# A fused attention and mixture-of-experts layer: the second stage's matmuls put in another order, with the lead scores in pairs

## The chip, the cores and the metric

The kernel runs on one core of a Trainium2 chip. The metric is the device time of one execution in microseconds (us), the lower the better. The five engines of the core that appear below are PE (TensorE, matmuls; its weight loads are listed apart as PEld), DVE (VectorE), ACT (ScalarE), POOL (GpSimd) and SP (SyncE, which issues the DMAs).

## What is computed

Eight sequences (batches) of 512 tokens with 128 features go through one transformer layer: a modulated layer norm, attention with a relative position term and a linear attention beside it, a residual, a second norm, and a layer of 32 small experts with one shared expert.

```python
h = layernorm(x) * (1 + ca) + sa
q, k, v = heads(h @ Wq.T + bq), heads(h @ Wk.T + bk), heads(h @ Wv.T + bv)   # 16 heads of 8
scores = (q @ k.T + q . rel_emb[clip(i - j)]) / sqrt(8)
local = softmax(scores) @ v
sigma = elu(q) + 1
linear = (sigma @ M) / (sigma @ z + 1e-6)
x = x + ga * ((gate * local + (1 - gate) * linear) @ Wo.T + bo)
h = layernorm(x) * (1 + cb) + sb
s = sigmoid(h @ gate_w.T)          # best 4 of 8 groups, best 8 experts, weights normalised, times 2.5
routed = sum_e combine_e * ((silu(h @ w_gate_e.T) * (h @ w_up_e.T)) @ w_down_e.T)
shared = (silu(h @ sh_gate.T) * (h @ sh_up.T)) @ sh_down.T
x = x + gb * (routed + shared)
```

## The kernel before

The engines run programs of their own, written out by hand, and meet in semaphores: a `wait_ge(sem, n)` holds the engine that has it, and all that is queued behind it on that engine. The eight batches go through a software pipeline with two stages for each batch b. Batches 1 to 6 are a hardware loop (`Fori(1, B - 1)`) on every engine; batch 0 before it and batch 7 behind it are written out.

- `attend(b)`, the first stage: 64 groups of full scores (PE), their exponentials (ACT) and the products with the values (PE). Between them PE, ACT and DVE prepare batch b+1 (norm, projections, linear attention).
- `after_attend(b)`, the second stage, is a list of slots, `SLOTS` of them, in which three kinds of work are interleaved on PE, ACT, DVE and POOL. First the tail of batch b: the context is turned (L1180), divided and combined with the linear part (`combine_heads`), turned, multiplied by Wo (L1189), turned, added to x (`residual`), normed, turned, routed (L1202), and DVE chooses the experts (`rank_groups`, `choose_experts`, `weigh_experts`). The tables `PE_AT`, `ACT_AT` and `DVE_AT` say at which step each goes; slot k has the steps 3k, 3k+1 and 3k+2. Second the experts of batch b-1, one block of two experts in a slot from slot `FIRST_BLOCK` on, 17 blocks (the last is the shared expert): gate (three matmuls into bank 4), up (three into bank 5), spread (the routing weights of the two experts over their rows, bank 6), down (bank 7, two blocks later). ACT takes the silu of the gate and copies the spread out, DVE multiplies (L794), POOL weighs (L459). Third the lead scores of batch b+1: 32 units u (`lead_scores`, called leads below), each two content matmuls (L1033) and four relative ones (L1042) into one of two bank pairs, banks 0 and 1 or 2 and 3; DVE takes the maximum of each (`lead_maxima`, L779). They give the number subtracted before the exponential. `LEADS` says how many units go into each slot.
- Behind the last lead the maxima are turned (`turn_col_max`, L1051), negated on DVE, and go through two DMAs, one behind the other, into `qst`; `attend(b+1)` waits for these (`max_in`).

A lead may only write its bank pair when DVE has read the unit two before (`group_maxima`). In a slot PE does one lead, then gate, the second lead, up, spread and down, with the steps between. The turned context lies in banks 4 to 7, where the expert blocks write, so block 0 comes in slot 1, behind the first three leads and the turned `comb`.

Two stretches have no expert blocks: the leads of batch 0 ahead of the first `attend` (called the prelude below), 32 calls of `lead_scores` in a row, and the second stage of batch 0. Behind the loop, the second stage of batch 7 has no leads, and `feed_last` runs the experts of batch 7 alone.

A matmul in fp32 is two records in the trace; `two_part_product` is three matmuls with fp32r operands.

Of the kernel before, what the change touches and what calls it, by code (L numbers as in the profile page):

```python
# [81 lines left out]
def build(nc, a, out):  # L82
    ctx = ExitStack()
    with ctx:
# [194 lines left out]
        PE_AT = dict(context=1, comb=4, attn=5, attn_turn=7, h2=13, route=16)  # L279
        ACT_AT = dict(comb=4, attn=5, h2=13, route=16)  # L280
        DVE_AT = dict(comb=1, hand=3, residual=7, norm=10, rank=17, choose=20, weigh=23)
# [3 lines left out]
        LEADS = [3, 3] + [2] * 13  # L285
# [4 lines left out]
        FIRST_BLOCK = 1  # L290
        SECOND_NORM = 4
# [120 lines left out]
        def _(pool):  # L412
# [67 lines left out]
            def one_batch(b, feed):  # L480
                first_norm(b + 1)
                query_copies(b + 1)
                content_operands(b + 1)
                rel_operands(b + 1)
                for k in range(SLOTS):
                    if k == SECOND_NORM:
                        second_norm(b)
                    if feed and 2 <= k < BLK + 2:
                        weigh_block(b - 1, k - 2)
# [4 lines left out]
            for k in range(SLOTS):  # L494
                if k == SECOND_NORM:
                    second_norm(B - 1)
                if 2 <= k < BLK + 2:
                    weigh_block(B - 2, k - 2)
# [136 lines left out]
        def _(dve):  # L635
# [182 lines left out]
            def after_attend(b, feed, maxima_next):  # L818
# [8 lines left out]
                def combine_heads():  # L827

                    dve.wait_ge(ctx_turned, b + 1)
                    local = ps[:, 4:8, :].rearrange("p n (h m) -> p (n h) m", m=32)  # L830
                    link(dve.reciprocal(den_inv[:], local[:, :, HD]))
                    link(dve.tensor_scalar(den_inv[:], den_inv[:], gate[:], None, ALU.mult))
                    link(dve.tensor_tensor(comb.rearrange("p n (h d) -> p (n h) d", d=HD), local[:, :, 0:HD],
                                           den_inv[:].unsqueeze(2).broadcast_to([P, KB * H, HD]), ALU.mult))
                    dve.tensor_tensor(comb, comb, linear[:], ALU.add).then_inc(comb_done, 1)
# [133 lines left out]
        def _(pe):  # L969
# [44 lines left out]
            def lead_scores(b, u):  # L1014
                if u % (NL // N_OPS) == 0:
                    part = u // (NL // N_OPS)
                    pe.wait_ge(content_ready, ONE + N_OPS * b + part + 1)
                    pe.nop(nofuse=True)
                    pe.wait_ge(rel_ready, ONE + N_OPS * b + part + 1)
                    pe.nop(nofuse=True)  # L1020
                if u == 0:
                    pe.wait_ge(exps, ONE + KB * NG * b)
                    pe.nop(nofuse=True)
                elif u == 1:
                    pe.wait_ge(linear_halves, ONE + 2 * (b + 1))
                    pe.nop(nofuse=True)
                else:
                    pe.wait_ge(group_maxima, NL * b + u - NPAIR + 1)
                    pe.nop(nofuse=True)
                pair = 2 * (u % NPAIR)  # L1030
                for s in range(2):
                    rows = slice(SLOT * s, SLOT * (s + 1))
                    pe.matmul(bank[pair + s],  # L1033
                              content_op[rows, 2 * u:2 * u + 2].rearrange("p c a i -> p (c a i)"),
                              k_pc[rows, 0, :], start=True, stop=False, tile_position=(SLOT * s, 0),
                              skip_group_check=True)
                for c in range(2):
                    j = 2 * u + c
                    t0 = S - 1 - HD * j
                    for s in range(2):  # L1040
                        rows = slice(SLOT * s, SLOT * (s + 1))
                        last = pe.matmul(ps[SLOT * c:SLOT * (c + 1), pair + s, :],  # L1042
                                         rel_op[rows, j].rearrange("p a i -> p (a i)"),
                                         rel_lead[rows, t0:t0 + S], start=False, stop=True,
                                         tile_position=(SLOT * s, SLOT * c), skip_group_check=True)
                last.then_inc(scores_a, 1)
# [112 lines left out]
            def after_attend(b, feed, maxima_next):  # L1159
# [14 lines left out]
                def steps(h):  # L1174
                    if h == PE_AT["context"]:
                        pe.wait_ge(ctx_copied_a, 2 * b + 2)
                        pe.wait_ge(ctx_copied_v, 2 * b + 2)
                        for n in range(KB):
                            for c in range(4):
                                last = pe.transpose(cut(bank[4 + n], c), cut(ctx_t[:, c, :], n), ident[:])  # L1180
# [25 lines left out]
                for k in range(SLOTS):  # L1206
# [3 lines left out]
                    for u in leads[:1]:  # L1210
                        lead_scores(b + 1, u)
# [3 lines left out]
                    for u in leads[1:2]:  # L1215
                        lead_scores(b + 1, u)
                    if feed and 0 <= n <= BLK:
                        up_block(b - 1, n)
                    for u in leads[2:]:
                        lead_scores(b + 1, u)  # L1220
                    if feed and 0 <= n < BLK:
                        spread_block(b - 1, n, *tail_reader(k))
                    steps(3 * k + 2)
                    if feed and 2 <= n < BLK + 2:
                        down_block(b - 1, n - 2)
                    if maxima_next and k == TURN_AT:
# [35 lines left out]
            for u in range(NL):  # L1262
                lead_scores(0, u)
# [77 lines left out]
```

## Time and profile before

| | |
|---|---|
| median of 3 runs | 1387.42 us (1384.71 to 1393.13) |
| the profiled execution | 1389.6 us, of which its span 1387.8 us |
| PE busy | 1185.0 us (85%) |
| DVE busy | 742.3 us (53%) |
| ACT busy | 560.0 us (40%) |
| POOL busy | 352.8 us (25%) |
| granted TensorE clock, mean | 0.946 of full speed |

The span runs from the first instruction to the last. Busy PE counts a matmul from its start to its modelled end, and neighbours overlap, so what a matmul costs is read from start to start. The granted clock is 1.00 at 2.4 GHz and 0.50 at 1.2 GHz.

### The profile page before, as it was taken

Reading aid. Unit: us, or ns where it says so; the run is one execution under the profiler, and the core shown is the slowest. Engines: PE = TensorE matmul, PEld = TensorE weight load, DVE = VectorE, ACT = ScalarE, POOL = GpSimd, SP = SyncE. Lnnn points to the kernel's source line nnn. Section 1 sums busy time; section 2 is a strip of 40 time slices with the busy share of each in tenths; the row PEclk is TensorE's granted clock in tenths of the full one; section 3 lists DMA queues with packets and bytes.
Section 4 is the critical chain, followed back from the end, with each engine's and each line's share of the span. In section 5 each row is a group of like instructions: output and inputs, shape, how many; then the busy total and the mean of one; then the engine's idle time right before and its main releaser. Section 6 shows DMA issues by size and latency. Waiting matters only on the chain. (4 is left out here: it accounts for less than half of the span.)

```text
span 1387.8 us, 36495 instructions
## 1 busy us (share of the span) xinstructions
PE 1185.0 (85%) x14724; PEld 675.6 (49%) x14724; DVE 742.3 (53%) x1320; ACT 560.0 (40%) x916; POOL 352.8 (25%) x236
## 2 busy tenths in 40 slices
PE   2187976898889889898899988898898988998898
PEld 1124731673357533674347633575336733575454
DVE  7894568337834377245853378343862467402422
ACT  1103620653246432563336532464325622364443
POOL 5800500222224022151223222240220512200433
PEclk9999985899989999999999999999998999999999
DMA  5320221122002210022101220022100221000000
GB/s 161 91 74 25 68 72 51 27 65 80 30 19 67 46 70 9 20 67 67 56 2 34 71 77 26 19 67 48 67 10 19 68 78 45 10 3 9 1 9 8
DMA packets 51561, 63.61 MB, mean 46 GB/s; under 512 B 17200, under 2 KB 46768, under 8 KB 47152
## 3 DMA queue, kind: packets, MB, share of 16 engines
q1 hardware_dynamic: 51392, 61.16, 14.7%
q8 instruction: 130, 2.13, 0.6%
q14 instruction: 39, 0.32, 0.1%
HBM read 42.14 MB, written 19.01 MB: 44 GB/s over the span
## 5 line engine op out<-in xcount | busy, mean ns | idle before, releaser
L543 ACT ACTIVATE probs<-ps 128x512 f32<-128x512 f32 x512 | 294.1, 598 | 240.2 <-PE ps L1070 211.7
L779 DVE TENSOR_REDUCE col_max<-ps 128x2 bf16<-128x1024 f32 x256 | 308.8, 1227 | 119.4 <-PE ps L1042 117.8
L459 POOL TENSOR_TENSOR probs<-probs,spread 128x512 f32<-128x512 f32 x128 | 164.1, 1282 | 645.8 <-DVE probs L794 531.5
L1070 PE MATMUL ps<-qrel,rel 128*128 128x32 bf16 x5120 | 210.5, 194 | 0.0
L1070 PEld LDWEIGHTS ps<-qrel,rel 128*128 128x128 bf16 x5120 | 181.6, 102 | 0.0
L559 ACT ACTIVATE probs<-ps 128x512 f32<-128x512 f32 x136 | 81.3, 598 | 211.4 <-PE ps L1120 211.3
L1063 PE MATMUL ps<-qst,kst 128*128 128x64 bf16 x2560 | 137.0, 200 | 33.9 <-issue 17.7
L1086 PE MATMUL ps<-probs,v_ones 128*32 128x256 f32 x2048 | 158.6, 390 | 2.5 <-ACT probs L543 1.5
L1033 PE MATMUL ps<-k_pc,content_op 64*128 64x512 bf16 x512 | 115.7, 445 | 49.6 <-DVE col_max L779 46.5
L1063 PEld LDWEIGHTS ps<-qst,kst 128*128 128x128 bf16 x2560 | 104.3, 102 | 94.2 <-issue 78.1
L1153 PE MATMUL ps<-probs,wd 128*128 128x512 f32 x272 | 148.9, 639 | 0.0
L794 DVE TENSOR_TENSOR probs<-ps,probs 128x512 f32<-128x512 f32 x136 | 93.2, 685 | 78.9 <-PE ps L1120 66.0
L565 ACT COPY spread<-ps 128x512 f32<-128x512 f32 x128 | 75.2, 587 | 148.7 <-PE ps L1141 145.3
L1042 PE MATMUL ps<-rel_lead,rel_op 64*64 64x512 bf16 x1024 | 121.3, 464 | 0.0
L1033 PEld LDWEIGHTS ps<-k_pc,content_op 64*128 64x128 bf16 x512 | 27.3, 95 | 178.2 <-issue 178.2
L923 DVE COPY probs<-ps 128x512 f32<-128x512 f32 x16 | 10.3, 686 | 145.9 <-PE ps L1086 145.9
L1118 PE MATMUL ps<-h_hi,wg_lo 128*128 128x512 f32 x136 | 80.8, 594 | 0.9 <-issue 0.9
L1063 PEld LDWEIGHTS ps<-qst,kst_far 128*128 128x128 bf16 x1536 | 52.7, 98 | 38.0 <-ACT probs L543 28.3
L446 POOL TENSOR_TENSOR rel_op<-lead,ownb 128x1024 bf16<-128x1024 bf16 x32 | 63.5, 2014 | 28.0 <-DMA lead<-q_lead_rows 28.0
L1118 PE MATMUL ps<-h_hi,wu_lo 128*128 128x512 f32 x136 | 65.8, 484 | 4.4 <-DVE probs L794 3.6
L436 POOL TENSOR_TENSOR content_op<-q_pc,ownb 128x1024 bf16<-128x1024 bf16 x32 | 66.4, 2107 | 0.0
L1042 PEld LDWEIGHTS ps<-rel_lead,rel_op 64*64 64x64 bf16 x1024 | 30.5, 109 | 73.0 <-issue 73.0
(166 smaller groups left out, 1329.3 us busy)
## 6 DMA issues: line engine op xcount, KB each, us to landing
qst<-q_pieces SPq DMA_DIRECT2D x96, 64.0 KB
qrel<-q_pieces SPq DMA_DIRECT2D x32, 192.0 KB
qrel<-q_pieces SPq DMA_DIRECT2D x32, 128.0 KB
q_pieces<-q_pc SPq DMA_DIRECT2D x8, 384.0 KB, 3.0
k_pieces<-k_pc SPq DMA_DIRECT2D x8, 384.0 KB, 2.5
q_pieces<-q_even SPq DMA_DIRECT2D x8, 384.0 KB, 3.6
q_pieces<-q_odd SPq DMA_DIRECT2D x8, 384.0 KB, 4.2
k_pieces<-far_pc SPq DMA_DIRECT2D x8, 384.0 KB, 4.9
```

The source lines that it names most:

```text
L459: pool.tensor_tensor(inner[:, n % NINNER, :], gated[:, n % NGATED, :], spread[:, n % NSPREAD, :], ALU.mult).then_inc(inner_done, 1)
L543: act.activation(probs[:, u % 2, :, q0:q0 + QG], bank[n % NT].rearrange("p (h q) -> p h q", q=QG), ACT.Exp, scale=SCORE_SCALE).then_inc(ex ...
L559: act.activation(silu_g[:, n % 2, :], bank[4], ACT.Silu).then_inc(silu_done, 1)
L779: dve.tensor_reduce(col_max[:, :, u], ps[:, pair:pair + 2, :], AX_X, ALU.max).then_inc(group_maxima, 1)
L794: dve.tensor_tensor(gated[:, n % NGATED, :], bank[5], silu_g[:, n % 2, :], ALU.mult).then_inc(gated_done, 1)
L1033: pe.matmul(bank[pair + s], content_op[rows, 2 * u:2 * u + 2].rearrange("p c a i -> p (c a i)"), k_pc[rows, 0, :], start=True, stop=False, ...
L1042: last = pe.matmul(ps[SLOT * c:SLOT * (c + 1), pair + s, :], rel_op[rows, j].rearrange("p a i -> p (a i)"), rel_lead[rows, t0:t0 + S], sta ...
L1063: last = pe.matmul(dst.rearrange("p (s a q) -> p a s q", s=2, a=HP)[:, hp], cut(keys[:, hp, :], kb), qst[:, :, hp, QG * g:QG * (g + 1)], s ...
L1070: last = pe.matmul(by_query[:, :, j:j + 2], rel[:, t0:t0 + P], qrel[:, :, q0:q0 + 2], start=False, stop=(j == QG - 2), skip_group_check=True)
L1086: last = pe.matmul(ps[32 * j:32 * (j + 1), 4 + c, QU * half:QU * (half + 1)], v_ones[:, kb, 4 * c + j, :], probs[:, u % 2, 4 * c + j, :], ...
L1118: pe.matmul(dst, w_lo, h2_hi[:], start=True, stop=False)
L1153: pe.matmul(bank[7], wd[:, n, :], src, start=(n == 0), stop=(n == BLK)).then_inc(down_mm, 1)
```

## The change

The second stage's slots get another order, and three things move with it. The two leads of a slot are issued in one call: the content matmuls of both units, then the relative matmuls of both. Gate, up, spread and down of a block follow each other without a lead between. The turned context goes to banks 0 to 3, the lead banks, so that expert blocks can start in slot 0; the first lead waits for `comb_done` instead. The tables follow: leads two to a slot in slots 1 to 16, 18 slots instead of 19, the tail's steps earlier or later by some. The prelude's leads are paired too.

```diff
-        PE_AT = dict(context=1, comb=4, attn=5, attn_turn=7, h2=13, route=16)
-        ACT_AT = dict(comb=4, attn=5, h2=13, route=16)
-        DVE_AT = dict(comb=1, hand=3, residual=7, norm=10, rank=17, choose=20, weigh=23)
+        PE_AT = dict(context=0, comb=4, attn=5, attn_turn=7, h2=11, route=13)
+        ACT_AT = dict(comb=4, attn=5, h2=11, route=13)
+        DVE_AT = dict(comb=0, hand=2, residual=7, norm=10, rank=14, choose=20, weigh=26)
...
-        LEADS = [3, 3] + [2] * 13
+        LEADS = [0] + [2] * 16
...
-        FIRST_BLOCK = 1
-        SECOND_NORM = 4
+        FIRST_BLOCK = 0
+        SECOND_NORM = 2
...
-                    if feed and 2 <= k < BLK + 2:
-                        weigh_block(b - 1, k - 2)
+                    if feed and k < BLK:
+                        weigh_block(b - 1, k)
...
-                    local = ps[:, 4:8, :].rearrange("p n (h m) -> p (n h) m", m=32)
+                    local = ps[:, 0:4, :].rearrange("p n (h m) -> p (n h) m", m=32)
...
-            def lead_scores(b, u):
...
+            def lead_scores(b, us):
+                for u in us:
...
+                    if u == 0:
+                        pe.wait_ge(exps, ONE + KB * NG * b)
+                        pe.nop(nofuse=True)
+                        pe.wait_ge(comb_done, ONE + b)
+                        pe.nop(nofuse=True)
+                    elif u == 1:
+                        pe.wait_ge(linear_halves, ONE + 2 * (b + 1))
+                        pe.nop(nofuse=True)
+                    else:
+                        pe.wait_ge(group_maxima, NL * b + u - NPAIR + 1)
+                        pe.nop(nofuse=True)
+                    pair = 2 * (u % NPAIR)
                     for s in range(2):
                         rows = slice(SLOT * s, SLOT * (s + 1))
+                        pe.matmul(bank[pair + s],
+                                  content_op[rows, 2 * u:2 * u + 2].rearrange("p c a i -> p (c a i)"),
+                                  k_pc[rows, 0, :], start=True, stop=False, tile_position=(SLOT * s, 0),
+                                  skip_group_check=True)
+                for u in us:
+                    pair = 2 * (u % NPAIR)
...
+                            last = pe.matmul(ps[SLOT * c:SLOT * (c + 1), pair + s, :],
...
+                    last.then_inc(scores_a, 1)
...
+                        if maxima_next:
+                            pe.nop(nofuse=True)
+                            pe.wait_ge(linear_halves, ONE + 2 * (b + 2))
                         for n in range(KB):
                             for c in range(4):
-                                last = pe.transpose(cut(bank[4 + n], c), cut(ctx_t[:, c, :], n), ident[:])
+                                last = pe.transpose(cut(bank[n], c), cut(ctx_t[:, c, :], n), ident[:])
...
-                    for u in leads[:1]:
-                        lead_scores(b + 1, u)
+                    lead_scores(b + 1, leads)
                     steps(3 * k + 1)
                     if feed and 0 <= n <= BLK:
                         gate_block(b - 1, n)
-                    for u in leads[1:2]:
-                        lead_scores(b + 1, u)
-                    if feed and 0 <= n <= BLK:
                         up_block(b - 1, n)
-                    for u in leads[2:]:
-                        lead_scores(b + 1, u)
                     if feed and 0 <= n < BLK:
                         spread_block(b - 1, n, *tail_reader(k))
-                    steps(3 * k + 2)
                     if feed and 2 <= n < BLK + 2:
                         down_block(b - 1, n - 2)
+                    steps(3 * k + 2)
...
-            for u in range(NL):
-                lead_scores(0, u)
+            for u in range(0, NL, NPAIR):
+                lead_scores(0, range(u, u + NPAIR))
```

The program has the same matmuls before and after. In the three places that follow, the names `h_hi` and `h_lo` are the two parts of the normed input, `content_op` and `rel_op` the stationary operands of the leads, `probs` the buffer that holds the tail's tiles. The after kernel's lines 1036, 1047, 1123 to 1125, 1146 and 1158 are the lines 1033, 1042, 1118 to 1120, 1141 and 1153 of before.

First PE in one slot of the loop with neither step nor wait of the tail, before, from the first lead to down:

```order
L1033 MATMUL ps<-k_pc,content_op 128x512 x2
L1042 MATMUL ps<-rel_lead,rel_op 64x512 x4
L1124 REGISTER_ALU
L1118 MATMUL ps<-h_hi,wg_lo 128x512
L1119 MATMUL ps<-h_lo,wg_hi 128x512
L1120 MATMUL ps<-h_hi,wg_hi 128x512
L1028 REGISTER_ALU
L1033 MATMUL ps<-k_pc,content_op 128x512 x2
L1042 MATMUL ps<-rel_lead,rel_op 64x512 x4
L1118 MATMUL ps<-h_hi,wu_lo 128x512
L1119 MATMUL ps<-h_lo,wu_hi 128x512
L1120 MATMUL ps<-h_hi,wu_hi 128x512
```

and the same slot after:

```order
L1036 MATMUL ps<-k_pc,content_op 128x512 x2
L1031 REGISTER_ALU
L1036 MATMUL ps<-k_pc,content_op 128x512 x2
L1047 MATMUL ps<-rel_lead,rel_op 64x512 x8
L1129 REGISTER_ALU
L1123 MATMUL ps<-h_hi,wg_lo 128x512
L1124 MATMUL ps<-h_lo,wg_hi 128x512
L1125 MATMUL ps<-h_hi,wg_hi 128x512
L1123 MATMUL ps<-h_hi,wu_lo 128x512
L1124 MATMUL ps<-h_lo,wu_hi 128x512
L1125 MATMUL ps<-h_hi,wu_hi 128x512
```

The second lead has moved up to the first, its content matmuls ahead of the first lead's relative ones, and gate and up stand in a row. Spread and down follow in both.

Second PE in the prelude, with the semaphores that it waits for, before, the third and the fourth lead:

```order
L1033 MATMUL ps<-k_pc,content_op 128x512 [waits group_maxima]
L1033 MATMUL ps<-k_pc,content_op 128x512
L1042 MATMUL ps<-rel_lead,rel_op 64x512 x4
L1033 MATMUL ps<-k_pc,content_op 128x512 [waits group_maxima]
L1033 MATMUL ps<-k_pc,content_op 128x512
L1042 MATMUL ps<-rel_lead,rel_op 64x512 x4
```

and after:

```order
L1036 MATMUL ps<-k_pc,content_op 128x512 [waits group_maxima]
L1036 MATMUL ps<-k_pc,content_op 128x512
L1036 MATMUL ps<-k_pc,content_op 128x512 [waits group_maxima]
L1036 MATMUL ps<-k_pc,content_op 128x512
L1047 MATMUL ps<-rel_lead,rel_op 64x512 x8
```

The second wait, for the maximum of the unit before this pair, now stands ahead of the relative matmuls of the first unit, where it stood behind them.

Third PE at the start of the second stage in the loop, before:

```order
L1033 MATMUL ps<-k_pc,content_op 128x512 x2
L1042 MATMUL ps<-rel_lead,rel_op 64x512 x4
L1176 REGISTER_ALU
L1180 MATMUL ps<-ident,probs 128x128 x16
L1025 ISA
L1033 MATMUL ps<-k_pc,content_op 128x512 x2
L1042 MATMUL ps<-rel_lead,rel_op 64x512 x4
L1033 MATMUL ps<-k_pc,content_op 128x512 x2
```

and after:

```order
L1188 MATMUL ps<-ident,probs 128x128 [waits linear_halves]
L1188 MATMUL ps<-ident,probs 128x128 x15
L1123 MATMUL ps<-h_hi,wg_lo 128x512 [waits h2_split]
L1124 MATMUL ps<-h_lo,wg_hi 128x512
L1125 MATMUL ps<-h_hi,wg_hi 128x512
L1123 MATMUL ps<-h_hi,wu_lo 128x512
L1124 MATMUL ps<-h_lo,wu_hi 128x512
L1125 MATMUL ps<-h_hi,wu_hi 128x512
L1146 MATMUL ps<-combine_t,sel 64x512 [waits combine_t_done]
L1146 MATMUL ps<-combine_t,sel 64x512
```

The sixteen turns of the context come first, and the gate, up and spread of block 0 stand where leads stood; the first lead follows them.

## Rows read from the trace of the kernel before

**Rows 1.** Windows, turned context to next full scores; columns busy time (count), PEclk, DMA share:

```profile
309.97:405.88 95.91, 81.86 (x402) 36.53 (x402) 65.98 (x120) 28.19 (x43) 21.44 (x17) 0.96 0.17 48
470.44:570.59 100.15, 86.22 (x402) 37.80 (x402) 66.12 (x119) 28.20 (x43) 21.38 (x17) 0.91 0.16 46
...
sum 483.92, PE 413.85 PEld 183.10 DVE 330.26 ACT 140.95 POOL 107.16; mean PE 82.77 PEld 36.62 DVE 66.05 ACT 28.19 POOL 21.43
...
1115.99:1208.91 92.92, 82.34 (x401) 36.32 (x402) 65.29 (x117) 26.90 (x42) 21.46 (x17) 0.96 0.16 46
1267.16:1334.31 67.15, 57.00 (x215) 32.75 (x215) 28.06 (x83) 26.77 (x42) 21.55 (x17) 0.95 0.01 4
```

**Rows 2.** Timeline of PE, a loop slot; columns start, length, engine, line, what:

```profile
537.37 0.39 PE L1033 MATMUL ps<-k_pc,content_op 64*128 64x512 bf16 x2
537.69 0.41 PE L1042 MATMUL ps<-rel_lead,rel_op 64*64 64x512 bf16 x4
538.03 0.50 PE L1118 MATMUL ps<-h_hi,wg_lo 128*128 128x512 f32 x1
538.13 0.19 PEld L1119 LDWEIGHTS ps<-h_lo,wg_hi 128*128 128x128 f32 x1
538.36 0.40 PE L1119 MATMUL ps<-h_lo,wg_hi 128*128 128x512 f32 x1
...
538.92 0.39 PE L1033 MATMUL ps<-k_pc,content_op 64*128 64x512 bf16 x2
...
541.87 0.39 PE L1033 MATMUL ps<-k_pc,content_op 64*128 64x512 bf16 x2
```

**Rows 3.** Timeline of PE, a slot without leads, the end of gate to spread:

```profile
555.74 0.39 PE L1120 MATMUL ps<-h_hi,wg_hi 128*128 128x512 f32 x1
...
555.97 0.40 PE L1118 MATMUL ps<-h_hi,wu_lo 128*128 128x512 f32 x1
...
556.75 0.41 PE L1141 MATMUL ps<-combine_t,sel 96*64 96x512 bf16 x2
```

**Rows 4.** Timeline of PE, steps of the tail (batch 2, then batch 7):

```profile
484.57 1.10 PE L1189 MATMUL ps<-probs,wo 128*128 128x512 f32 x2 [0.77 <-ACT spread L565]
...
490.86 0.41 PE L1141 MATMUL ps<-combine_t,sel 96*64 96x512 bf16 x2 [1.23 <-DVE x L841]
...
504.45 1.08 PE L1202 MATMUL ps<-w_router,probs 128*128 128x32 f32 x8
...
1267.16 1.94 PE L1180 MATMUL ps<-ident,probs 128*128 128x128 f32 x16 [1.50 <-DVE probs L923]
...
1271.49 1.12 PE L977 MATMUL ps<-ident,probs 128*128 128x128 f32 x4 [2.39 <-DVE probs L835]
```

**Rows 5.** Timeline of DVE, ranking and choosing and the leads behind each:

```profile
508.76 0.28 DVE L848 TENSOR_TENSOR biased<-score,b_router 128x128 f32<-128x128 f32 x1
...
513.08 2.36 DVE L779 TENSOR_REDUCE col_max<-ps 128x2 bf16<-128x1024 f32 x2
...
515.95 0.17 DVE L871 TENSOR_SCALAR group_mask<-group_left 128x32 f32<-128x32 f32 x1
...
519.34 2.36 DVE L779 TENSOR_REDUCE col_max<-ps 128x2 bf16<-128x1024 f32 x2
```

**Rows 6.** Timeline of PE, ends of the second stages of batches 0 and 2:

```profile
242.02 0.29 PE L1051 MATMUL ps<-identb,col_max 128*64 128x128 bf16 x1 [1.43 <-DVE col_max L779]
...
246.77 0.61 PE L1063 MATMUL ps<-qst,kst 128*128 128x64 bf16 x8 [3.88 <-DMA qst<-max_rows_by_slot]
...
570.59 0.40 PE L1063 MATMUL ps<-qst,kst 128*128 128x64 bf16 x8 [3.42 <-issue]
```

**Rows 7.** Timeline of DVE and PE in the prelude, one pair of leads:

```profile
71.24 2.37 DVE L779 TENSOR_REDUCE col_max<-ps 128x2 bf16<-128x1024 f32 x2 [0.25 <-PE ps L1042]
...
72.61 0.61 PE L1033 MATMUL ps<-k_pc,content_op 64*128 64x512 bf16 x2 [0.30 <-DVE col_max L779]
...
73.85 2.37 DVE L779 TENSOR_REDUCE col_max<-ps 128x2 bf16<-128x1024 f32 x2 [0.25 <-PE ps L1042]
```

More of the change, by code:

```diff
@@ L496, in _ @@
                     second_norm(B - 1)
-                if 2 <= k < BLK + 2:
-                    weigh_block(B - 2, k - 2)
+                if k < BLK:
+                    weigh_block(B - 2, k)
             for n in range(BLK):
@@ L1011, in linear_half @@
                 last.then_inc(linear_mm, 1)
-            def lead_scores(b, u):
[L1015 to L1039, printed above, removed]
@@ new lines, in lead_scores @@
+            def lead_scores(b, us):
+                for u in us:
+                    if u % (NL // N_OPS) == 0:
+                        part = u // (NL // N_OPS)
+                        pe.wait_ge(content_ready, ONE + N_OPS * b + part + 1)
+                        pe.nop(nofuse=True)
+                        pe.wait_ge(rel_ready, ONE + N_OPS * b + part + 1)
+                        pe.nop(nofuse=True)
[9 more added lines that the diff above has]
+                        pe.wait_ge(group_maxima, NL * b + u - NPAIR + 1)
+                        pe.nop(nofuse=True)
+                    pair = 2 * (u % NPAIR)
@@ L1040, in lead_scores @@
                     for s in range(2):
                         rows = slice(SLOT * s, SLOT * (s + 1))
[L1042 to L1046, printed above, removed]
+                        pe.matmul(bank[pair + s],
+                                  content_op[rows, 2 * u:2 * u + 2].rearrange("p c a i -> p (c a i)"),
+                                  k_pc[rows, 0, :], start=True, stop=False, tile_position=(SLOT * s, 0),
+                                  skip_group_check=True)
@@ new lines, in lead_scores @@
+                for u in us:
+                    pair = 2 * (u % NPAIR)
+                    for c in range(2):
+                        j = 2 * u + c
+                        t0 = S - 1 - HD * j
+                        for s in range(2):
+                            rows = slice(SLOT * s, SLOT * (s + 1))
+                            last = pe.matmul(ps[SLOT * c:SLOT * (c + 1), pair + s, :],
+                                             rel_op[rows, j].rearrange("p a i -> p (a i)"),
+                                             rel_lead[rows, t0:t0 + S], start=False, stop=True,
+                                             tile_position=(SLOT * s, SLOT * c), skip_group_check=True)
+                    last.then_inc(scores_a, 1)
@@ L1177, in steps @@
                         pe.wait_ge(ctx_copied_v, 2 * b + 2)
+                        if maxima_next:
+                            pe.nop(nofuse=True)
+                            pe.wait_ge(linear_halves, ONE + 2 * (b + 2))
                         for n in range(KB):
                             for c in range(4):
-                                last = pe.transpose(cut(bank[4 + n], c), cut(ctx_t[:, c, :], n), ident[:])
+                                last = pe.transpose(cut(bank[n], c), cut(ctx_t[:, c, :], n), ident[:])
                         last.then_inc(ctx_turned, 1)
```

## The prediction

> **What bounds the kernel now.** I read the windows first, one per second stage [rows 1]. Five turns of the loop take 483.92 us from the turned context to the next full scores, 96.8 each; the loop's last turn, which does not branch back, takes 92.92. PE is busy 82 of these, DVE 66, ACT 28, POOL 21: PE sets the pace, and DVE, two thirds busy, can make it wait. The granted clock is 0.96 in the first row and 0.91 in the second. Span times clock gives 92.1 and 91.1: the stages differ in the clock and little else, and some 4.8 us of the mean are lost to it.
>
> The timeline shows what PE's time goes into. An undisturbed slot lasts 541.87 - 537.37 = 4.50 us without a gap [rows 2]. Content to relative takes 0.32, relative to gate 0.34, gate's first to second matmul 0.33, all of gate 0.89. Where matmuls of one kind stand in a row a step of 512 columns costs less: 0.23 from gate's last matmul to up's first, and 0.32 again from up to spread, since 1.01 - 3 x 0.23 = 0.32 [rows 3]. So each change of kind costs about 0.1 us, and a slot has eight of them.
>
> Then the waits. In the prelude DVE is the bound: two maxima in 2.37, a gap of 0.24, 2.61 from pair to pair [rows 7].
>
> **The slot, part by part.** Gate and up in a row: 0.33 + 0.23 + 1.01 = 1.57 instead of 2 x 0.89, 0.21 saved. A pair of leads was 2 x (0.32 + 0.34) = 1.32. Now the first content pair keeps its 0.32 and the second adds one step, the same for the relative ones: 0.32 + 0.23 + 0.34 + 0.23 = 1.12, 0.20 saved. The trace has no two content pairs in a row. From below a pair costs 1.10 (no gap at all: a step falls to about 0.22), from above 1.32, as if each unit paid the change of kind. I take 1.12, since the step inside gate is the nearest row. The slot comes to 4.50 - 0.41 = 4.09, of which spread and down keep 4.50 - 1.32 - 1.78 = 1.40.
>
> Here a rule speaks against the change. The trace shows the load of gate's second weights at 538.13, while its first matmul streams through the same 128 rows until 538.36 [rows 2]. The Trainium skill ("TensorE: Matmul & The Clock Gate", Part 3, The mechanism) has it that a weight load overlaps a running matmul only when it is for another row group. Both content pairs use the same two row groups, so by that rule the pair stays near 1.32 and the slot at 4.29; by the row it is 4.09. The row is of full-height weights and not of half-height ones.
>
> **The loop's stage, laid out from the turned context at 0.** The sixteen turns last to 1.9; block 0's gate, up and spread, which stood behind three leads and now need none, follow to 3.8. The first lead waits for comb: 1271.49 - 1267.16 = 4.33 [rows 4]. Then slots 1 to 4: 4 x 4.09, less slot 1's missing down (1.06), plus the tail's steps on PE, three sets of turns at some 0.55 (half of the 1.12 at 1271.49, which ran at the lower clock: sixteen take 1.94), attention 1.1, route 1.0, together 3.7; plus its waits, which the order does not remove: the spread copy 0.8, the residual 1.2 [rows 4], the second norm an estimated 0.5. Slot 4 ends at 4.3 + 16.4 - 1.1 + 3.7 + 2.5 = 25.8.
>
> From there DVE decides for six slots. Ranking takes 513.08 - 508.76 = 4.3, choosing 519.34 - 515.95 = 3.4 [rows 5]; weighing I set at 3.4 too. Each now stands behind a pair's maxima and the block's product (0.7), and the next pair but one waits for the pair behind it (2.4). Ranking runs from 26.0 to 30.3, the pair's maxima to 32.7; PE, through with slot 5 and the first content pair at 30.2, waits 2.6. Slot 6 ends at 36.7 and slot 7 at 40.8. Choosing ends at 40.1, the maxima behind it at 42.5: a wait of 1.4; slots 8 and 9 end at 46.5 and 50.6. Weighing ends at 49.9, the maxima at 52.3: 1.4 again. Slot 10 ends at 56.3. Five slots of 4.09 run clear to 76.7, because DVE needs only 2.4 + 0.7 = 3.1 of each. Slot 16 has no spread, and its down joins the next: 1.12 + 1.57 + 1.9 = 4.6 brings the maxima's turn to 81.3. The last down, its scaling and the output's turn (2.9, the steps of before) end at 84.2.
>
> Behind that PE stands still for 3.4 at the loop's edge [rows 6], so the next scores start at 87.6. What these must wait for, the maxima through DVE and two DMAs, took 246.77 - 242.02 = 4.75 [rows 6] and is there at 86.1. In the kernel before four slots of blocks lay over it; now the loop's edge does, with 1.5 to spare. Should that cover go, 2 us a turn appear. The last turn has no edge and waits for it: 86.1.
>
> To this comes the clock. Behind the wait of 2.39 for comb four turns took 1.12, at the lower level [rows 4]; that wait is down to 0.5. The wait of 2.6 behind ranking is as long as the old one, so I expect one fall there, and now and then one behind the shorter two: 2.5 us a turn instead of 4.8. That makes 90.1 against 96.8, 6.7 less, five times: 33.5. The last turn: 88.7 against 92.9, 4.2. Batch 7's stage (67.15 at a clock of 0.95 [rows 1]) has no leads: block 0 fills 1.9 of the 2.39, a further block ahead of the second norm's turn some 1.4, and the clock may give back 2.4: 5.7. Together 43.4 gained.
>
> **What it costs where no expert block stands between.** In the prelude a lead's relative matmuls used to run while DVE took the other unit's maximum. Now both stand behind the second wait. DVE ends a pair; 0.14 later (72.61 less the end of the first maximum, 71.24 + 1.23) PE starts the second content pair; 1.24 after that, at these rows' pace, DVE gets the first relative result [rows 7]. The gap is 1.38 instead of 0.24: 1.13 a pair, 15 times, and 0.4 for the first pair: 17.3. All of it is on the path: behind the maxima DVE cuts the table on which the first full scores wait. The rows' matmuls last as long as at the lower level, and with more waiting I see no reason for them to be faster; were they, it would be about 10.
>
> Batch 0's stage pays the same where DVE has no tail work behind a pair: 12 of 16 pairs, 13.6, and 0.7 because the first lead no longer runs ahead of the context: 14.3. Together 31.6.
>
> **The sum.** 1389.6 - 43.4 + 31.6 = 1377.8 by the profiled execution's own time. That execution is 2.2 above the median of 1387.4, so I predict 1376.
>
> **Rivals.**
>
> The units of a pair do not overlap. A pair then costs 1.32, and 16 x 0.20 x 6 = 19 us of the gain are missing: 1395, slower than before, for the prelude's 31.6 is paid in any case. It decides from a pair of 1.24 on, where the gain is gone (11.8 / 96 = 0.12 a pair). For it: each change between the leads' two kinds shows the 0.1, and no row shows two units in a row. Against it: gate to gate. By the skill's rule above it would come out so.
>
> The clock holds. If PE keeps the upper level through the wait behind ranking, as it did in most of the stages behind waits of 1.7, the 2.5 a turn stay away, six times: 1361. Against it: the wait is 2.6, and one of 2.39 was followed by slow turns.
>
> The maxima's DMAs come out. If the edge's 3.4 is no cover (the engine waiting there for something that moves with it), some 2 us a turn appear: 1388, no change. Against it: the row at 570.59 shows no engine and no DMA as the releaser.
>
> That the change does not do what it says I leave out: the order shows it.
>
> **How the numbers follow.** My forecast has 0.46, with its own range 1366 to 1386; no overlap 0.17 (1395); the clock holds 0.20 (1361); the DMAs come out 0.07 (1388); something else 0.10. About 1% is what a measurement of this kernel can tell from no change: faster is below 1373.5, slower above 1401.3. Faster: a third of the forecast's share 0.16, the clock nearly all 0.19, of the rest 0.05, in all 0.40. Slower: a fifth of no overlap and a quarter of the rest, 0.06. The same: 0.54. The range 1358 to 1395 leaves out the lower end of the clock's case, the upper half of no overlap's and part of the rest, under 2 in 10.
>
> **What would show it.** Right: late slots of 4.1 us, a pair of leads from first content to gate in 1.1, block 0 directly behind the turned context, the prelude's pairs 3.7 apart instead of 2.6, a wait of some 2.6 on the maxima in the slot behind ranking, and loop stages of about 90. Wrong: slots of 4.3; stages of 87 or 94; the prelude's first full scores less than 12 us later than before; or a wait on the maxima's DMA at the start of a loop turn.

## The result and the profile after

The changed kernel takes 1351.99 us (median of 4 runs, 1350.57 to 1353.67) against 1386.07 of the kernel before beside it (1382.26 to 1393.13): a ratio of 0.975 (0.972 to 0.978). The forecast was 1376, with 1358 as the lower end: the direction was right, the gain three times as large as forecast. The profiled execution took 1353.67 us, its span 1351.9, both some 36 less than before.

The windows view of the changed kernel shows where it went: three turns of the loop (batches 3 to 5) from turned context to next full scores and the sum of all five that branch back, then batch 0's stage, the loop's last turn, and batch 7's stage up to the first gate of `feed_last`.

```profile
640.61:726.61 86.00, 74.53 (x407) 34.47 (x408) 66.10 (x118) 27.73 (x43) 21.41 (x17) 1.00 0.18 53
791.66:877.94 86.28, 75.80 (x407) 35.13 (x408) 65.27 (x120) 27.73 (x43) 21.38 (x17) 0.97 0.18 53
942.66:1028.63 85.97, 75.84 (x407) 35.23 (x408) 65.12 (x118) 27.73 (x43) 21.39 (x17) 0.98 0.18 53
sum 430.65, PE 375.25 PEld 173.75 DVE 328.96 ACT 138.66 POOL 106.99; mean PE 75.05 PEld 34.75 DVE 65.79 ACT 27.73 POOL 21.40
...
198.93:276.68 77.75, 42.77 (x236) 13.33 (x236) 51.81 (x102) 5.56 (x7) 1.01 (x1) 0.58 0.19 54
1093.08:1177.83 84.75, 75.83 (x407) 35.23 (x407) 65.13 (x118) 26.45 (x42) 21.39 (x17) 0.98 0.18 50
...
1237.38:1298.15 60.77, 53.80 (x214) 30.64 (x215) 28.12 (x83) 26.51 (x42) 21.55 (x17) 1.00 0.02 5
```

Against [rows 1]: five turns take 430.65 instead of 483.92, 86.1 each instead of 96.8; the last 84.75 instead of 92.92, batch 7's stage 60.77 instead of 67.15. Together 67.8 gained. PE is busy 75 of a turn instead of 83, DVE 66 as before. And in the changed kernel the length of a turn does not follow the clock: 86.28 at 0.97, 85.97 at 0.98, 86.00 at 1.00. Batch 0's stage takes 77.75 instead of 64.61. The windows view of the kernel before shows that stage and the shortest of its turns that branch back:

```profile
182.16:246.77 64.61, 41.98 (x230) 14.21 (x230) 51.52 (x102) 5.57 (x7) 1.01 (x1) 0.61 0.23 65
...
634.93:730.20 95.27, 81.08 (x402) 35.84 (x402) 66.11 (x120) 28.20 (x43) 21.46 (x17) 0.97 0.17 48
```

With 95.27 at 0.97 and 100.15 at 0.91 [rows 1], the turns of the kernel before did follow the clock.

The timeline of DVE and PE in the prelude shows the other loss; columns are start, length, engine, line, what, and in brackets the idle time ahead with its releaser:

```profile
72.83 2.36 DVE L779 TENSOR_REDUCE col_max<-ps 128x2 bf16<-128x1024 f32 x2 [1.38 <-PE ps L1047]
74.20 0.61 PE L1036 MATMUL ps<-k_pc,content_op 64*128 64x512 bf16 x2 [1.00 <-DVE col_max L779]
75.33 0.61 PE L1036 MATMUL ps<-k_pc,content_op 64*128 64x512 bf16 x2 [0.52 <-DVE col_max L779]
...
76.57 2.36 DVE L779 TENSOR_REDUCE col_max<-ps 128x2 bf16<-128x1024 f32 x2 [1.38 <-PE ps L1047]
...
127.71 0.28 PE L1056 MATMUL ps<-identb,col_max 128*64 128x128 bf16 x1 [2.13 <-DVE col_max L779]
```

DVE's gap is 1.38 instead of 0.24 [rows 7], from pair to pair 3.74 instead of 2.61. The maxima's turn at the prelude's end comes at 127.71. In the kernel before it came at 110.33, 17.4 earlier:

```profile
110.33 0.28 PE L1051 MATMUL ps<-identb,col_max 128*64 128x128 bf16 x1 [1.43 <-DVE col_max L779]
```

The timeline of PE: the waits of one turn of the loop (batch 3), then a slot without a wait and the next scores of the same turn, then the end of the last turn:

```profile
645.06 0.61 PE L1036 MATMUL ps<-k_pc,content_op 64*128 64x512 bf16 x4 [0.76 <-DVE probs L835]
...
671.78 0.39 PE L1036 MATMUL ps<-k_pc,content_op 64*128 64x512 bf16 x2 [1.39 <-DVE col_max L779]
672.91 0.39 PE L1036 MATMUL ps<-k_pc,content_op 64*128 64x512 bf16 x2 [0.74 <-DVE col_max L779]
...
681.32 0.39 PE L1036 MATMUL ps<-k_pc,content_op 64*128 64x512 bf16 x2 [0.41 <-DVE col_max L779]
682.45 0.39 PE L1036 MATMUL ps<-k_pc,content_op 64*128 64x512 bf16 x2 [0.74 <-DVE col_max L779]
...
690.83 0.39 PE L1036 MATMUL ps<-k_pc,content_op 64*128 64x512 bf16 x2 [0.38 <-DVE col_max L779]
...
699.89 0.60 PE L1036 MATMUL ps<-k_pc,content_op 64*128 64x512 bf16 x4
...
700.98 0.50 PE L1123 MATMUL ps<-h_hi,wg_lo 128*128 128x512 f32 x1
...
703.96 0.60 PE L1036 MATMUL ps<-k_pc,content_op 64*128 64x512 bf16 x4
...
726.61 0.60 PE L1068 MATMUL ps<-qst,kst 128*128 128x64 bf16 x8 [3.30 <-issue]
...
1173.13 0.24 PE L1056 MATMUL ps<-identb,col_max 128*64 128x128 bf16 x1
...
1177.83 0.41 PE L1068 MATMUL ps<-qst,kst 128*128 128x64 bf16 x8 [1.97 <-DMA qst<-max_rows_by_slot]
```

The free slot lasts 703.96 - 699.89 = 4.07 (4.50 in [rows 2]), the pair 700.98 - 699.89 = 1.09 instead of 1.32. The wait for comb, 2.51 in the loop's turns before and 2.39 in [rows 4], is 0.76. Behind ranking PE waits twice, 1.39 and 0.74, with a content pair between, and twice behind choosing; behind weighing it is the same again. I call the slots from ranking to weighing (5 to 10) held by DVE, slots 11 to 16 free.

### The profile page after: what moved, and what is told of

Its sections match the earlier page's. It is cut to its first block and busy times, and to the rows that moved or that the text cites. A ratio compares the mean times of both kernels' runs of the same rounds, so it can differ in the third digit from the quotient of the medians.

```text
span 1351.9 us, 36517 instructions
## 1 busy us (share of the span) xinstructions
PE 1133.5 (84%) x14724; PEld 661.6 (49%) x14724; DVE 736.6 (54%) x1320; ACT 559.6 (41%) x916; POOL 351.4 (26%) x236
## 5 line engine op out<-in xcount | busy, mean ns | idle before, releaser
L779 DVE TENSOR_REDUCE col_max<-ps 128x2 bf16<-128x1024 f32 x256 | 302.3, 1226 | 107.8 <-PE ps L1047 106.2
L559 ACT ACTIVATE probs<-ps 128x512 f32<-128x512 f32 x136 | 81.3, 598 | 276.5 <-PE ps L1125 275.6
L1036 PE MATMUL ps<-k_pc,content_op 64*128 64x512 bf16 x512 | 98.2, 431 | 76.6 <-DVE col_max L779 67.2
L1036 PEld LDWEIGHTS ps<-k_pc,content_op 64*128 64x128 bf16 x512 | 22.2, 95 | 185.4 <-issue 185.2
L565 ACT COPY spread<-ps 128x512 f32<-128x512 f32 x128 | 74.9, 585 | 65.4 <-PE ps L1146 65.4
L1047 PE MATMUL ps<-rel_lead,rel_op 64*64 64x512 bf16 x1024 | 94.9, 451 | 0.0
L1123 PE MATMUL ps<-h_hi,wg_lo 128*128 128x512 f32 x136 | 75.8, 557 | 0.9 <-issue 0.9
L1068 PE MATMUL ps<-qst,kst_far 128*128 128x64 bf16 x1536 | 65.8, 195 | 0.6
L719 DVE CAST q_pc<-q_t 128x512 bf16<-128x512 f32 x8 | 3.4, 428 | 111.4 <-ACT q_t L518 111.4
```

The costliest lines, as they stand in the source:

```text
L559: act.activation(silu_g[:, n % 2, :], bank[4], ACT.Silu).then_inc(silu_done, 1)
L779: dve.tensor_reduce(col_max[:, :, u], ps[:, pair:pair + 2, :], AX_X, ALU.max).then_inc(group_maxima, 1)
L1036: pe.matmul(bank[pair + s], content_op[rows, 2 * u:2 * u + 2].rearrange("p c a i -> p (c a i)"), k_pc[rows, 0, :], start=True, stop=False, ...
L1047: last = pe.matmul(ps[SLOT * c:SLOT * (c + 1), pair + s, :], rel_op[rows, j].rearrange("p a i -> p (a i)"), rel_lead[rows, t0:t0 + S], sta ...
L1068: last = pe.matmul(dst.rearrange("p (s a q) -> p a s q", s=2, a=HP)[:, hp], cut(keys[:, hp, :], kb), qst[:, :, hp, QG * g:QG * (g + 1)], s ...
L1123: pe.matmul(dst, w_lo, h2_hi[:], start=True, stop=False)
```

## The experiments

Turns below are from turned context to next full scores in the run's profiled execution; 86.1 is the changed kernel's.

**Single leads where no blocks stand.** In the prelude `lead_scores(0, [u])` for each u, and in the second stage:

```diff
-                    lead_scores(b + 1, leads)
+                    if feed:
+                        lead_scores(b + 1, leads)
+                    else:
+                        for u in leads:
+                            lead_scores(b + 1, [u])
```

> The units of a lead pair go back to one after the other where no expert blocks stand between them: in the prelude and in batch 0's stage; the loop stays as in the changed kernel. Theory (the pairs cost the alternation with DVE there, 17.4 us in the prelude and 13.1 in batch 0's stage as the two traces differ): turn of the maxima back at about 110.3, batch 0's stage 64.6 to 65.5, time 1352 - 17.4 - 13.1 = 1322 (1319 to 1327). Rival (the losses come from elsewhere: the prelude from the context's banks or the wait for comb, batch 0's stage from the new positions of the tail): the prelude comes back, the stage keeps 8 us or more of its 13, time 1330 or more.

Measured: 1328.69 us (1323.97 to 1328.86), 0.957 of before (0.954 to 0.960). The maxima's turn is back at 110.85. Batch 0's stage, windows view:

```profile
182.70:248.07 65.37, 42.21 (x235) 14.02 (x236) 51.83 (x102) 5.57 (x7) 1.01 (x1) 0.60 0.23 65
```

Both losses are the pairing's: 65.37 is within 0.8 of before. That stage scatters between runs with the same code there, 75.3 to 77.8 with pairs, 65.4 and, in a run below, 67.7 without. In the profiled executions the span falls by 29.7, near the 30.5 expected. The medians differ by 23.3, 1.7 beyond the range expected, for three of the five runs took 5 us longer than the other two, at a granted clock of 0.948 against 0.954 and 0.957.

This run, whose loop is that of the changed kernel, also tells of the clock. It fell behind ranking in all six turns. Five of them take what they take in the changed kernel (86.1 to 86.3, the last 84.7). In one, where the lower level lasted some 6 us instead of 4, the turn is 1.3 longer:

```profile
461.59:549.02 87.43, 77.14 (x408) 35.37 (x408) 65.12 (x118) 27.77 (x43) 21.41 (x17) 0.95 0.18 52
```

**Units one after the other in the loop, still ahead of gate.** The inverse condition: single calls if `feed`, the pair otherwise.

> In the loop the two leads of a slot stand still ahead of gate, but one whole unit after the other. Theory (a second unit in a row saves 0.2 us of kind changes): slots of 4.27 to 4.30 instead of 4.07 where DVE does not hold PE, 11 or so of 17 a turn, so 2.0 to 2.5 a turn and 12 to 15 us in all: 1364 to 1367. Rival (where DVE holds PE the pair costs what it saves, since its second unit stands behind the later maximum, so that pairing is worth little): loop turns within 0.8 us of 86.1, time 1352 to 1357, though the free slots are 4.27.

Measured: 1352.13 us (1348.09 to 1353.46), 0.974 (0.971 to 0.976), the time of the changed kernel. Timeline of PE, behind ranking and two free slots:

```profile
671.61 0.39 PE L1036 MATMUL ps<-k_pc,content_op 64*128 64x512 bf16 x2 [1.16 <-DVE col_max L779]
...
672.74 0.39 PE L1036 MATMUL ps<-k_pc,content_op 64*128 64x512 bf16 x2 [0.40 <-DVE col_max L779]
...
698.57 0.39 PE L1036 MATMUL ps<-k_pc,content_op 64*128 64x512 bf16 x2
...
702.88 0.39 PE L1036 MATMUL ps<-k_pc,content_op 64*128 64x512 bf16 x2
```

The free slot is 4.31, so a pair does save 0.24. But the second wait is 0.40 instead of 0.74 and there is none behind choosing: slot 11 begins 53.8 after the turned context instead of 55.2, so the held slots run 1.4 us faster without pairs, the six free ones 6 x 0.24 = 1.4 slower. The rival's reading holds: in the loop pairing is worth nothing.

**Pairs in the free slots alone.** Prelude single, and `if feed and 11 <= k` in the diff above.

> The leads stand one unit after the other wherever DVE sets the pace (the prelude, batch 0's stage, the loop's slots 1 to 10) and as pairs in the loop's slots 11 to 16 alone. Theory (a pair costs the second wait of 0.74 in the slots that DVE holds and saves 0.24 in the free ones, and with all pairs or none the two cancel): slots 11 to 16 at 4.07, started some 1.2 us earlier than in the changed kernel, turns of 84.7 to 85.2 instead of 86.1, time 6 to 8 us under the kernel with pairs in the whole loop and single units where no blocks stand: 1317 to 1322. Rival (the ends of the turn are held by something else, the maxima's transfer behind the loop's edge): turns of 86, time 1324 to 1329.

Measured: 1319.79 us (1313.12 to 1322.38), 0.950 (0.947 to 0.952): the theory, and the fastest kernel of this study, 2.4% under the changed one. Windows view, two turns:

```profile
313.44:398.13 84.69, 76.39 (x408) 35.64 (x408) 65.20 (x119) 27.77 (x43) 21.43 (x17) 1.00 0.18 54
...
611.40:697.46 86.06, 77.86 (x408) 36.41 (x408) 65.29 (x118) 27.77 (x43) 21.40 (x17) 0.97 0.18 53
```

Three turns that branch back take 84.5 to 84.8. The other two, in which the clock fell behind ranking, take 86.06 and 86.39: here, where PE waits less behind it, a fall does cost some 1.5.

**Gate between the leads again.**

```diff
-                    lead_scores(b + 1, leads)
+                    lead_scores(b + 1, leads[:1] if feed else leads)
                     steps(3 * k + 1)
                     if feed and 0 <= n <= BLK:
                         gate_block(b - 1, n)
+                    if feed and len(leads):
+                        lead_scores(b + 1, leads[1:])
+                    if feed and 0 <= n <= BLK:
                         up_block(b - 1, n)
```

> In the loop gate stands between the two leads of a slot and up behind the second, as in the kernel before; all the rest is as in the changed kernel. Theory (only the slots that DVE does not hold pay for the six changes of kind; in the others PE waits less): free slots 4.50 instead of 4.07, six or seven of them a turn, the slots before ranking a little later, so 2.5 to 4 us a turn and 15 to 24 in all: 1367 to 1376. Rival one (the slot's saving counts in every slot, as the prediction's sum by slots suggests): 0.41 x 16 = 6.6 a turn, 39 in all: 1391. Rival two (DVE sets the turn's length, the order within a slot is worth nothing): within 3 us of 1352.

Measured: 1370.92 us (1369.66 to 1373.47), 0.988 (0.985 to 0.990): 19 more than the changed kernel, as the theory has it. Timeline of PE, a free slot, then windows of three turns:

```profile
701.60 0.39 PE L1036 MATMUL ps<-k_pc,content_op 64*128 64x512 bf16 x2
...
706.10 0.39 PE L1036 MATMUL ps<-k_pc,content_op 64*128 64x512 bf16 x2
```

```profile
sum 267.86, PE 242.85 PEld 105.96 DVE 200.35 ACT 83.51 POOL 64.53; mean PE 80.95 PEld 35.32 DVE 66.78 ACT 27.84 POOL 21.51
```

A free slot is 4.50 again, 0.43 more. Were that paid in all sixteen slots, a turn would grow by 6.9; it grows by 89.3 - 86.1 = 3.2, of which six free slots give 2.6. Half of a slot's saving counts.

**Blocks from slot 1.** `FIRST_BLOCK = 1`, nothing else.

> The expert blocks start in slot 1 instead of slot 0, as in the kernel before; so PE waits bare for comb (some 2.7 us instead of 0.76), and one more slot of blocks stands behind the last lead. Theory (block 0 in the wait saves its own 1.9 us and the step at the end, and now and then the clock's fall): turns 2 to 5 us longer than 86.1, of which the clock has less than 1.5: 1364 to 1382. Rival (the end of a turn is held by the maxima's transfer and by the loop's edge, under which a further slot finds room): turns less than 1.5 us longer, under 1361.

Measured: 1379.90 us (1376.21 to 1384.65), 0.993 (0.991 to 0.995): 28 more, at the upper end. Timeline of PE, the wait for comb in one turn, and the windows view of that turn:

```profile
653.05 0.61 PE L1036 MATMUL ps<-k_pc,content_op 64*128 64x512 bf16 x4 [2.48 <-DVE probs L835]
```

```profile
648.61:737.99 89.38, 74.75 (x408) 34.56 (x408) 65.31 (x119) 28.05 (x43) 21.33 (x17) 1.00 0.17 51
```

The clock stays at 1.00 behind a bare wait of 2.48, in four of six turns; the three of them that branch back take 89.4 to 89.6, some 3.3 longer all the same. Nearly all of it comes at the end: slot 11 begins 55.5 after the turned context (55.2 in the changed kernel), the maxima's turn 82.1 (80.0), the next scores 89.4. So of the theory's two savings the step at the end, a slot of blocks behind the last lead, is nearly all. Two turns in which the clock fell behind comb took 90.2 and 90.4. In the profiled execution, 24 longer, the six turns together add 20. Batch 7's stage adds 7.4, and the rest is some 3 shorter. That stage takes 68.21 instead of 60.77, at a clock of 0.90:

```profile
1254.43:1322.64 68.21, 59.26 (x215) 33.34 (x215) 27.32 (x83) 26.99 (x42) 21.52 (x17) 0.90 0.01 4
```

What of the 7.4 is the clock's this run does not separate. Starting the blocks in slot 0 is the largest single part of the gain, and in the loop mostly not because of the clock.

**Block 0's products made small in the loop.** Gate and up of block 0 become one product of 64 columns each, spread 64 columns, so that the wait is bare while all else stands.

> In the loop the gate, up and spread products of expert block 0 are cut to 64 columns and one product (part of the computation is left out), so that PE's wait for comb is bare again, about 2.2 us instead of 0.76; what waits for comb starts no earlier. Theory (the bare wait let the clock fall in the kernel before, and its cover keeps it up): slow rows behind the wait, granted clock of the loop stages 0.90 to 0.96, turns 2 to 5 us longer than 86.1, time 1364 to 1381. Rival (the cover is not what holds the clock): clock of 0.97 to 1.00 as in the changed kernel, turns within 0.5 us of 86.1, time 1350 to 1355.

Measured: 1356.21 us (1355.45 to 1361.14), 0.978 (0.975 to 0.982). Timeline of PE in the turn of batch 4, then the window of this turn:

```profile
796.89 0.61 PE L1036 MATMUL ps<-k_pc,content_op 64*128 64x512 bf16 x4 [2.19 <-DVE probs L835]
...
799.23 0.63 PE L1126 MATMUL ps<-h_lo,wg_hi 128*128 128x512 f32 x1
...
825.19 0.39 PE L1036 MATMUL ps<-k_pc,content_op 64*128 64x512 bf16 x2 [1.42 <-DVE col_max L779]
```

```profile
792.44:880.10 87.66, 74.64 (x404) 34.76 (x404) 66.22 (x119) 27.66 (x43) 21.43 (x17) 0.98 0.18 52
```

Two of six turns fell to the lower level behind the wait (0.63 for a row that is 0.40 at the upper one), and were 1.2 to 1.6 longer; four did not. Here the fall is paid, and the row at 825.19 shows why: it lies ahead of ranking, so the slot behind ranking begins 825.19 - 792.44 = 32.75 after the turned context instead of 671.78 - 640.61 = 31.17, with the same wait in front. DVE's work came later too, and no wait took the delay up. The time is between both theories, nearer the rival: with the clock's cover gone it rises by 4 us, not by 12 to 29.

**Both waits ahead of both content products.** In `lead_scores` the loop over the units is split behind the waits.

> The waits of both units of a lead pair stand ahead of the pair's content products, so that behind ranking PE waits once for 2.1 to 2.5 us instead of 1.39 and 0.74 with a content pair of 0.32 between. Theory (one bare wait of that length lets the clock fall; the split kept it up): rows at the lower level behind ranking in most turns, turns 2.5 us longer than the content pairs explain, which is at most 0.32 for each of the slots held by DVE, some 1 to 2 a turn: 1352 + 6 x 3.5 to 4.5 = 1373 to 1379, clock under 0.97. Rival (the clock does not fall behind such a wait there): rows as fast as before, turns 0.5 to 2 longer, 1355 to 1364; the prelude and batch 0's stage add 16 and 12 times up to 0.32 us to either figure, 9 us at most.

Measured: 1367.65 us (1363.51 to 1369.58), 0.985 (0.982 to 0.988); 6.4 of it in the prelude, where the pair's first content product now waits too. Timeline of PE behind ranking in the turn of batch 3, then windows of a turn without a fall and of this one:

```profile
684.03 1.00 PE L1037 MATMUL ps<-k_pc,content_op 64*128 64x512 bf16 x4 [2.53 <-DVE col_max L779]
...
686.55 0.63 PE L1125 MATMUL ps<-h_lo,wg_hi 128*128 128x512 f32 x1
```

```profile
349.09:436.21 87.12, 73.99 (x407) 34.03 (x408) 66.37 (x120) 27.77 (x43) 21.42 (x17) 0.99 0.19 53
...
651.68:738.84 87.16, 75.53 (x408) 34.62 (x408) 65.37 (x120) 27.77 (x43) 21.42 (x17) 0.98 0.19 53
```

The clock fell behind the 2.53 in four of six turns, so the theory's first half is right. Its price is not: the turn without takes 87.12, the one with 87.16, and the time stays below the 1373 to 1379 expected. Only the last turn paid: the lower level lasted longer there (0.96 over the turn), and slot 10 begins 53.2 after the turned context instead of 52.0 in the turn shown.

**The tail's later steps where they stood** (`h2=13, route=16` on PE and ACT; `rank=17, choose=20, weigh=23`).

> The tail's later steps return to the half slots of the kernel before (the second norm's turn 13, routing 16, ranking 17, weighing 23 instead of 11, 13, 14, 26). Theory (earlier ranking only shifts where PE waits: DVE's work is the same, and the free slots follow behind weighing wherever that stands): turns within 1.5 us of 86.1, time 1345 to 1361. Rival (ranking and weighing closer together leave DVE no slot to catch up between them, and the waits grow): turns 1.5 to 4 us longer, 1361 to 1376.

Measured: 1356.75 us (1354.50 to 1357.69), 0.977 (0.974 to 0.980): 4.8 more, inside the theory's range; turns take 86.7 to 88.1, two of five beyond its 1.5. In all of them the clock fell behind ranking; in these two it fell behind weighing as well, where no wait follows (0.95 over the turn against 0.97 and 0.98).

**The last three parts at once** (gate between, blocks from slot 1, the tail's steps).

> Three parts undone at once: gate between the leads, blocks from slot 1, the tail's later steps where they stood; kept are the paired leads of the prelude and batch 0 and the context turned into the lead banks ahead of all leads. Theory (the parts add, and little else is in a turn): 1352 + 19 + 28 + 5 = 1404 (1399 to 1409), turns of 86.1 + 3.2 + 3.7 + 1.3 = 94.3, against 96.8 in the kernel before; the 2.5 left are the three leads that no longer stand ahead of the context, by which comb's turn comes 2.8 earlier. Rival one (the parts hide each other in DVE's slots): under 1397. Rival two (longer slots bring the clock's falls of the kernel before back): over 1411, clock of the stages 0.91 to 0.96.

Measured: 1411.03 us (1406.69 to 1411.91), 1.015 of before (1.010 to 1.020). Windows view, five turns:

```profile
816.50:913.21 96.71, 83.89 (x408) 36.23 (x408) 66.36 (x118) 28.18 (x43) 21.41 (x17) 0.96 0.16 47
...
sum 480.08, PE 418.09 PEld 181.49 DVE 331.75 ACT 140.92 POOL 107.09; mean PE 83.62 PEld 36.30 DVE 66.35 ACT 28.18 POOL 21.42
```

Turns of 96.0, 1.7 over the sum of the single parts, at a clock of 0.95 to 0.97: between theory and second rival. (The time is above the kernel before's because the pairs in the prelude and in batch 0's stage are still there.) So 9.9 of the 10.7 that a turn gained are these three parts with the falls of the clock that come back when all three are undone. What is left for the rest of the change, the leads that no longer stand ahead of the context among it, is 0.8, not the 2.5 expected.

## Why the prediction was right and wrong

**The two losses were right.** Prelude 17.4 for 17.3, batch 0's stage 13.1 for 14.3, both by the reason given; single leads there give them back. That the second came so close is in part luck, since the stage scatters by 2 to 3 us.

**The slot was right, but its saving counts only as the layout counted it, not slot by slot.** 4.07 for 4.09, the pair 1.09 for 1.12. The rival in which the units do not overlap is out: the pair costs what gate to gate suggested. The Trainium skill's rule ("TensorE: Matmul & The Clock Gate", Part 3, The mechanism), by which a weight load overlaps a running matmul only for another row group, does not show in this pair's 1.09; the same section excepts a load into the background weight buffer. But that rival's price, 0.20 x 16 x 6 = 19 us, was wrong in kind. With the units apart the time is the same: ten of the sixteen slots are held by DVE or lie ahead of it, and there a pair saves nothing and makes DVE wait for the second content product.

**The step that failed: the clock.** The working put a fall behind ranking into every turn, at 2.5 us, 15 in all. It came in three of six turns (batches 4 to 6) and cost nothing, and with single leads where no blocks stand in all six, where five cost nothing. The timeline of PE in the turn of batch 4 shows why:

```profile
822.78 0.39 PE L1036 MATMUL ps<-k_pc,content_op 64*128 64x512 bf16 x2 [1.39 <-DVE col_max L779]
...
825.14 0.63 PE L1124 MATMUL ps<-h_lo,wg_hi 128*128 128x512 f32 x1
...
833.36 0.61 PE L1036 MATMUL ps<-k_pc,content_op 64*128 64x512 bf16 x4
...
841.94 0.39 PE L1036 MATMUL ps<-k_pc,content_op 64*128 64x512 bf16 x2 [0.37 <-DVE col_max L779]
```

The rows behind the waits are at the lower level (0.63 against 0.40), and slots 6 and 7 end later. But the pair behind choosing, which waited 0.41 and 0.74 in batch 3's turn, comes at 833.36 without a wait: the slow rows took the place of the next wait, and slot 10 begins 841.94 - 791.66 = 50.28 after the turned context, against 690.83 - 640.61 = 50.22 in batch 3's turn. DVE set when slot 10 could go on, at either level. My sum added the fall to a layout that had 1.4 of waiting right behind it. The rival "the clock holds" (1361) was nearest for a reason it did not give. Span times clock, by which the 4.8 of before were read, gives what PE loses. A turn loses as much only where no later wait takes it up: in the kernel before, where the clock fell ahead of ranking in every turn, it nearly did (100.15 at 0.91 against 95.27 at 0.97), here it did not.

**The layout was 1.6 too long**, a size and not a mechanism. Slot 4 ended at 25.6 after the turned context for 25.8, so the front was right. The timeline of DVE behind it:

```profile
666.42 0.28 DVE L848 TENSOR_TENSOR biased<-score,b_router 128x128 f32<-128x128 f32 x1
...
670.40 2.36 DVE L779 TENSOR_REDUCE col_max<-ps 128x2 bf16<-128x1024 f32 x2
...
679.94 2.36 DVE L779 TENSOR_REDUCE col_max<-ps 128x2 bf16<-128x1024 f32 x2
...
689.46 2.36 DVE L779 TENSOR_REDUCE col_max<-ps 128x2 bf16<-128x1024 f32 x2
```

Counted from the turned context at 640.61, ranking ended at 29.8 for 30.3 (it took 670.40 - 666.42 = 3.98, not the 4.3 of [rows 5]), choosing at 39.3 for 40.1, weighing at 48.8 for 49.9. The maxima's turn came at 80.0 for 81.3 and the scores at 86.0 for 87.6, behind the loop's edge of 3.30 that was forecast (3.42 in [rows 6]). No single term did it: from one of these marks to the next the layout was 0.2 to 0.3 too long. The last turn, without an edge, ended on the maxima's DMA, 1177.83 - 1173.13 = 4.70 behind their turn (4.75 forecast).

In sum: five turns 4.0 below the forecast, the last 4.0, batch 7 0.7, batch 0's stage 1.2, together 25.7; the profiled execution came out 24.1 below the 1377.8. Of the 25.7, 15 are the clock's price, some 9 the layout of the loop's turns, 2 the two other stages.

**Open** is what brings the clock down. Behind the wait for comb, of 2.48 to 2.51, it fell in every turn of the kernel before, in two of six with blocks from slot 1, and in four of six with all three parts undone. A filler in that wait of the kernel before was not tried: all eight banks are in use there. So how much of the 10.7 is the clock is known only within bounds. The mean turn of before is 1.5 longer than its shortest, which had one fall itself; if the whole of the lost clock counted, it would be the 4.8 of the prediction. The 1.7 a turn that the three parts together cost more than singly lies between.

## What to carry to other kernels

Lay out a stage by which engine lets each slot go on, and price an edit only in the slots that wait for its engine: the 0.41 saved per slot counted for half, and what pairing saved in the loop's free slots, 0.24 in each, it lost again in the slots that DVE held. Batch two units of one kind where the matmul engine sets the pace and alternate them where the reader does; doing each in its place took 2.4% more off. A fall of the clock is a price only where no wait follows that would absorb it, and one that delays the awaited engine's own input moves that wait along.

## What was not expected of the hardware

The lower level followed like waits in some turns and not in others of one execution: 2 of 6 behind 2.19 us, 2 of 6 and in another kernel 4 of 6 behind 2.48, 6 of 6 behind 2.51, 4 of 6 behind 2.53. Behind 1.39 and 0.74 with a content pair between it was 3 of 6 in the changed kernel and 6 of 6 with single leads where no blocks stand, though the loop is the same. Where I followed one, the slow rows lasted 2.5 to 4 us, in one turn some 6, and in the changed kernel and its variants a fall cost a turn between nothing and 1.6 us.
